# Storing the 4-bit weight codes of a feed-forward layer as int8 instead of int32 in HBM

## What was changed

Both tensors of codes are declared in HBM as int8, and the host stores them so. Tiles, transfers, their order and the arithmetic on the chip stay. Each contiguous run of 128 codes is 128 bytes in HBM where it was 512; it still arrives as 128 bf16 values, 256 bytes, and the DMA converts int8 to bf16 instead of int32 to bf16. The scales stay f32.

```diff
+I8 = mybir.dt.int8
...
-    wupqT = dram("wupqT", [D, FF], I32, kind="ExternalInput")
+    wupqT = dram("wupqT", [D, FF], I8, kind="ExternalInput")
...
-    wdnqT = dram("wdnqT", [FF, D], I32, kind="ExternalInput")
+    wdnqT = dram("wdnqT", [FF, D], I8, kind="ExternalInput")
...
-        "wupqT": np.ascontiguousarray(np.asarray(w_up_q, dtype=np.int32).T),
+        "wupqT": np.ascontiguousarray(np.asarray(w_up_q, dtype=np.int32).T).astype(np.int8),
...
-        "wdnqT": np.ascontiguousarray(np.asarray(w_dn_q, dtype=np.int32).T),
+        "wdnqT": np.ascontiguousarray(np.asarray(w_dn_q, dtype=np.int32).T).astype(np.int8),
```

## The program it belongs to

```python
def dequant4bit(q, scale):                      # q is int32, values 0..15
    return (q.astype(jnp.float32) - 7.5) * jnp.repeat(scale, 64, axis=1)

x  = layernorm(x + attention(x))                # x: (4, 2048, 2048) f32
y1 = x @ dequant4bit(w_up_q, w_up_scale).T + b_up + x @ a_up @ b_upl
x2 = relu(y1)                                   # (4, 2048, 8192)
y2 = x2 @ dequant4bit(w_down_q, w_down_scale).T + b_down + x2 @ a_dn @ b_dnl
x  = layernorm(x + y2)
```

## Baseline

| | us |
|---|---|
| time, median of 2 runs | 3036.99 |
| the two runs | 2956.2 and 3117.77 |
| time of the profiled execution | 2912.99 |
| its span (slowest core, core 2) | 2911.1 |
| TensorE busy | 2113.2 (73%) |
| VectorE busy | 677.5 (23%) |
| GpSimd queue's DMA: packets, MB written | 627184, 189.54 |
| in the chain that ended last: TensorE, DMA | 42%, 36% |

### Its profile

How to read it: one execution, slowest core, us unless ns; L and a number is a source line. 1 busy time by engine, 2 the same in 40 slices (tenths; PEclk the granted TensorE clock), 3 DMA queues, 4 the chain that set the end, 5 groups by cost and what they waited for, 6 DMA issues and landing times.

```text
span 2911.1 us, 31854 instructions; the slowest of 8 cores (2848.9 to 2911.1 us)
## 1 busy us (share of the span) xinstructions
PE 2113.2 (73%) x11704; PEld 1024.6 (35%) x11856; DVE 677.5 (23%) x721; ACT 427.9 (15%) x884; POOL 440.5 (15%) x469
## 2 busy tenths in 40 slices
PE   0799996787697775586465778777878877788761
PEld 0344446777643332232122333223333333333310
DVE  0000000000020113301513324242332424242456
ACT  0112111121132134014210000101000010101031
POOL 2000000000000000101022223131322323232200
PEclk9999998899888887797688989898989989899975
DMA  9672323323323730679199999999999999999812
GB/s 126 93 104 31 44 31 52 54 42 53 59 52 94 120 76 1 177 131 111 18 95 99 99 93 102 98 102 86 111 91 106 101 101 111 94 120 94 80 22 109
DMA packets 729859, 246.13 MB, mean 85 GB/s; under 512 B 597520, under 2 KB 716352, under 8 KB 729696
## 3 DMA queue, kind: packets, MB, share of 16 engines
q0 software_dynamic: 627184, 189.54, 67.4%
q1 hardware_dynamic: 102528, 54.55, 6.9%
HBM read 404.10 MB, written 25.17 MB: 147 GB/s over the span
## 4 chain that ended last, share of the span: by engine, by line
PE 42%; DMA 36%; DVE 7%; issue 6%; ACT 4%; another core or an unknown queue 3%; POOL 2%; DVEq 0%; ACTq 0%; SPq 0%; POOLq 0%
DMA s_us<-sexpu 11%; DMA s_ds<-sexpd 10%; PE pp L380 10%; PE pp L829 8%; DMA v_scr<-s_qev 8%; PE pp L878 7%; PE pp L510 4%; PE pp L595 3%; PE pp L643 3%; PE pp L415 3%; DMA s_wo<-woutT 2%; DVE s_uq L759 1%; DMA s_vp<-v_scr 1%; POOL s_dq L167 1%
## 5 line engine op out<-in xcount | busy, mean ns | idle before, releaser
L829 PE MATMUL pp<-s_xlnb,s_uq 128*128 128x512 bf16 x2005 | 512.6, 411 | 193.2 <-DVE s_uq L759 179.0
L878 PE MATMUL pp<-s_x,s_dq 128*128 128x512 bf16 x2006 | 479.7, 395 | 149.9 <-DVE s_acc L887 120.6
L380 PE MATMUL pp<-s_xbf,s_wq 128*128 128x512 bf16 x1506 | 334.1, 382 | 97.9 <-DMA s_wq<-wqkvT 90.5
L829 PEld LDWEIGHTS pp<-s_xlnb,s_uq 128*128 128x128 bf16 x2048 | 210.5, 104 | 483.3 <-issue 282.8
L878 PEld LDWEIGHTS pp<-s_x,s_dq 128*128 128x128 bf16 x2048 | 200.8, 101 | 428.5 <-issue 222.5
L415 PE MATMUL pp<-s_wq,s_xbf 128*128 128x128 bf16 x4096 | 266.1, 229 | 85.1 <-ACT s_qev L425 84.6
L415 PEld LDWEIGHTS pp<-s_wq,s_xbf 128*128 128x128 bf16 x4096 | 252.3, 103 | 99.0 <-issue 93.8
L842 ACT ACTIVATE s_x<-pp,s_bu 128x512 bf16<-128x512 f32 x128 | 87.9, 687 | 1206.0 <-PE pp L836 1184.7
L759 DVE SCALAR_TENSOR_TENSOR s_uq<-s_uq,s_us 128x2048 bf16<-128x2048 bf16 x64 | 145.8, 2289 | 469.4 <-DMA s_us<-sexpu 469.4
L380 PEld LDWEIGHTS pp<-s_xbf,s_wq 128*128 128x128 bf16 x1536 | 150.6, 98 | 280.9 <-issue 103.0
L789 DVE SCALAR_TENSOR_TENSOR s_dq<-s_dq,s_ds 128x1024 bf16<-128x1024 bf16 x128 | 156.8, 1225 | 351.0 <-DMA s_ds<-sexpd 351.0
(11 more groups left out here) (83 smaller groups left out, 969.9 us busy)
## 6 DMA issues: line engine op xcount, KB each, us to landing
s_uq<-wupqT POOLq DMA_DIRECT2D x64, 512.0 KB, 13.8
s_us<-sexpu POOLq DMA_DIRECT2D x64, 512.0 KB, 18.9
s_dq<-wdnqT POOLq DMA_DIRECT2D x128, 256.0 KB, 5.8
s_ds<-sexpd POOLq DMA_DIRECT2D x128, 256.0 KB, 6.7
s_wq<-wqkvT POOLq DMA_DIRECT2D x24, 1024.0 KB, 12.9
s_wo<-woutT POOLq DMA_DIRECT2D x16, 1024.0 KB, 12.0
s_vp<-v_scr SPq DMA_DIRECT2D x16, 1024.0 KB, 6.7
s_xbf<-xT POOLq DMA_DIRECT2D x16, 512.0 KB, 36.6
```

What stands on the lines that cost most here:

```text
L380: e.matmul(pp[bank][:, 0:tn], buf[:, dc * PA + oc * 128: dc * PA + oc * 128 + 128], s_xbf[:, dc * T + t0: dc * T + t0 + tn], start=(dc == ...
L829: e.matmul(pp[bank][:, 0:tn], uq_v[u % NBUF][:, dc, :], s_xlnb[:, dc * TO + t0: dc * TO + t0 + tn], start=(dc == 0), stop=False)),
L878: e.matmul(pp[bank][:, 0:tn], dq_v[key % NBUF][:, i, :], s_x2[:, i * TO + t0: i * TO + t0 + tn], start=(i == 0), stop=(i == GS - 1))),
```

## On the chip

New time over old: 0.9095, so faster.

| | before | after |
|---|---|---|
| time, median, us | 2965.05 | 2674.33 |
| ratio | | 0.9095, interval 0.9049 to 0.914 |
| span of the profiled execution, slowest core, us | 2911.1 | 2664.2 |
| feed-forward of that core, us | 1360 | 1126 |

A forecast was written before the change was run, and what follows sets the result against it. Transfers, costing by packet, were taken to bound the feed-forward; 215 to 240 us saved there, less what TensorE takes back, left 160 us off the profiled 2913, a little more for other executions: 2770 us, range 2640 to 2935.

The forecast's parts named there:

- Transfers bound the feed-forward.: Feed-forward, 1420 to 2780 us: 46.5% of the waits on landing scales, queue at 110.3% of 16 engines, cost by packet.
- The cut of the read from 512 to 128 bytes makes a code packet 13 to 15 ns cheaper, 215 to 240 us in all.: Feed-forward: straight line between 64- and 512-byte reads; 262,144 packets, half of all, 13 to 15 ns less each over 16 engines.
- TensorE takes part of it back, so count 160 us.: Feed-forward: TensorE's products need over 1000 us at clock 0.9, two nearly equal streams stall each other; 160 us remain.
- The strongest way to the other side: converting int8 costs 10 ns more, 3080 us.: Code packets: int8 conversion in the DMA costs 10 ns more than int32, adding 164 us; any slower result had chance 0.06.
- If the price goes by written bytes, the time stays near 2930.: Packets: written side sets the price, so shorter reads gain nothing; called less likely, any result within 2% had chance 0.22.

## Afterwards

### Why the prediction came out as it did

The main cause of the gain is that the two cores of a neighbouring pair slow each other's small reads, so that transfers bound the feed-forward, and that int8 codes cut every second read from 512 to 128 bytes. In one execution with int32 on cores 0, 1 and 2, the feed-forward lasted 1441 and 1437 us on the neighbours 0 and 1 and 1077 us on core 2, whose neighbour was idle. With int8 on cores 0 and 1 it fell from 1426 and 1448 us to 1131 and 1123 us, 295 to 325 us less. On one core alone the same change brought 41 us, from 1079 to 1037; there TensorE sets most of the pace already. With all 8 cores the profiled runs show 1360 us before and 1126 us after, and the kernel takes 0.9095 of its time.

Point by point:

- "Transfers bound the feed-forward." Right, with the neighbour at work. The landing of scales held 46.5% of the chain of waits before and 16.8% after, while TensorE's two main lines rose from 33.7% to 59.2%.
- "The cut of the read from 512 to 128 bytes makes a code packet 13 to 15 ns cheaper, 215 to 240 us in all." The stretch lost 234 us, but that the sum was met is partly luck. The price was worked out as one that a packet has by its own read, from packets of 64 and of 512 bytes that were both recorded with all cores running; the neighbour isn't in it. With one core alone the int32 packets pass in 1082 us, 33.4 ns of an engine each (16 x 1082 / 518,112) for 42.0 with all cores. So 8.6 ns of each packet went with the neighbours, more than the 7.2 that int8 took off with all cores, and even the 33.4 hold waiting for TensorE, which released an up panel's codes every 7.3 us. A code packet's own price fell too: on one core alone an up panel's codes land after 4.9 us for 7.7 and the scales behind them after 7.8 for 9.6, by a rough estimate from these landings 14 to 22 ns for each of 2048 code packets on 16 engines, the size forecast or more. How the 234 us divide between the packet's own shorter read and less waiting for the neighbour no run shows; one core with int8 beside a neighbour with int32 would tell.
- "TensorE takes part of it back, so count 160 us." This step failed: it took 55 to 80 us from the transfers' gain, and the stretch lost 234 us, not 160. These 74 us are most of the 96 by which 2770 us lay above the measured 2674.33; 13 more are the earlier start of the feed-forward. The step took TensorE's work at the clock of 0.9 that the feed-forward had while it waited for transfers, over 1000 us, and added stalls between two nearly equal streams, without a number. After the change the stretch shows a granted clock of 0.97 and 988 us of TensorE for 1045. With int8 and one core the stretch goes down to 1041 us, so the floor lay below 1126 us.
- "The strongest way to the other side: converting int8 costs 10 ns more, 3080 us." Nothing of it is seen. Nor is a dear conversion of int32 the main reason for the gain: the kernel that converts int32 needs 1077 us for the stretch on a core without its neighbour.
- "If the price goes by written bytes, the time stays near 2930." Refuted by the result: the 131.42 MB written in the stretch are the same.

Row pitch is not the main cause. With int8 codes left at the addresses that they had as int32, the ratio to before is 0.9152 (0.9047 to 0.9257), and the interval overlaps that of the change (0.9049 to 0.914). The feed-forward then took 1138 to 1167 us on the eight cores, for 1108 to 1124 with the change and 1317 to 1363 before; whether these 30 us come from the pitch isn't shown.

Not settled: what the two cores share. It has to do with the reads, since packets and written bytes stayed as they were; whether it is the memory itself or the way to it no run here tells. Nor does bytes read tell all: codes stored as bf16 read more than int8 and give a ratio of 0.8965, int16 with the same bytes as bf16 took 2743.65 and 2781.89 us where bf16 took 2650.00.

### What to carry to other kernels

A price per transfer that is read from a trace with all cores running holds the neighbour's traffic in it; run the same program once on a single core before taking it for the core's own. Where both cores of a pair read short runs all the time, cutting the bytes read can pay several times what it pays on one core (295 to 325 us for 41 here). The single core has a trap of its own: where another engine sets the pace there, its time hides what the transfers save, and the landing of a transfer tells more (4.9 us for 7.7 here). And a floor of TensorE should be worked out at the clock that it will have when it no longer waits, not at the one that it had while waiting.

### What the runs showed of the hardware

Neighbours slow each other at the start too, where rows of 8192 bytes are read and 4096 written. The DMA view of the kernel before, first 40 to 60 us on core 2 with all 8 cores running, then 20 to 40 us on core 0 alone, which is earlier in the same load:

```profile
DMA packets 939, 3.42 MB, mean 171 GB/s; under 512 B 105, under 2 KB 105, under 8 KB 939
```

```profile
DMA packets 1169, 4.26 MB, mean 213 GB/s; under 512 B 128, under 2 KB 128, under 8 KB 1169
```

The input is f32 and arrives as bf16, so twice as much is read: 342 GB/s with the neighbour, 426 without. In the execution on cores 0, 1 and 2, the two neighbours wrote 173 GB/s in 40 to 60 us, and core 2, without its neighbour, 213 in 20 to 40 us. The Trainium skill, "HBM Reference", section "Specifications (TRN2)", says that the two cores of a pair share one memory of about 716 GB/s, that a core streaming alone reaches about 425 and that each of two gets about 358. The 426 and 342 GB/s agree with it for long rows.

In the feed-forward the neighbours slowed each other at far less. With int32 each core wrote 97 GB/s and so read 194, both of a pair 388 GB/s; a core without its neighbour wrote 122 and read 244, where TensorE held it back. By the share in bytes that the Trainium skill gives, the pair would not have to wait at 388 GB/s. The measurement decides: with runs of 512 bytes at these strides the neighbours do slow each other there. Why two cores by themselves (1426 and 1448 us) were slower than the eight (1317 to 1363 us in the profiled run) stays open; on the chip where the two ran alone, one execution on eight cores took 2952.93 us and the one on two 2981.73.

The recorded time of one packet misled: most packets of the feed-forward last 41 ns in the records before, after, and with int32 on one core, while 42.0, 34.8 and 33.4 ns of an engine's time went by for each. What changed is how closely packets follow and overlap: the queue's share of the engines was 110.3%, 122.9% and 126.4%.
